# The stage that prepares self-attention's inputs: row normalisation of a later batch moved from a batch's head to between its key and query stacks

### What does this kernel compute?

```python
x = x + _L0_xattn_ref(_layernorm(x), ctx_1024, ctx_1024, mask, ...)   # x1
x = x + _L0_ffn_ref(_layernorm(x), ...)
# the cross-attention ends with
    return out @ W_o.T + b_o
# _L0_ffn_ref begins with
    h = _rms(x, n1_w)
    heads = lambda w_: (h @ w_.T).reshape(B, T, HEADS, HD).transpose(0, 2, 1, 3)
    q = _rms(heads(wq), qn_w)
    k = _rms(heads(wk), kn_w)
    v = heads(wv)
```

### What was edited?

Within batch b, `rows_xn` and `rows_nat` now work on batch b + 2 and stand on VectorE behind `head_squares`, ahead of the copies of the stacks; `outputs` now works on b + 3 and follows them. TensorE transposes `nat` of b + 2 between the stacks of keys and those of queries, and begins a batch with `project_out`. ScalarE copies those transposes (`rows_copies`) behind the key stacks and `head_root`, ahead of the query stacks. GpSimd's root for `rows_nat` follows its two subtractions. What the loop's first batch needs is done ahead of the loop, the counts of the semaphores follow, and the amount of work is the same. The diff, with the counts of the storing queue left out:

```diff
--- before.py
+++ after.py
@@ -1136,12 +1136,14 @@
     BY_DVE = 4
     PAIRS = H // 2
     M_U, S_U = 2 * TT + 2 * PAIRS // BY_DVE, 2 * KT + TT + 2 * (PAIRS - PAIRS // BY_DVE)
-    M_FIRST, S_FIRST = 3 * TT, 2 * KT + TT
+    M_FIRST, S_FIRST = 3 * TT, 4 * KT + TT
     INPUTS = 16 + LOAD_OUTPUTS
 
+    STACKS = PAIRS - PAIRS // BY_DVE
+
 
     M_ENDING = (M_FIRST + (B - 2) * M_U, M_FIRST + (B - 1) * M_U - TT)
-    S_ENDING = (S_FIRST + (B - 2) * S_U, S_FIRST + (B - 1) * S_U)
+    S_ENDING = (S_FIRST + (B - 2) * S_U, S_FIRST + (B - 1) * S_U - 2 * KT)
     with ExitStack() as ctx:
         m = Memory(nc, ctx, sems, "inputs", banks)
         sb, sem = m.sb, m.sem
...
@@ -1259,14 +1262,15 @@
             root(0, ln_in, ln_out, ln_ms[:], ln_rs[:], half[:, 0:TT])
             root(0, rms_in, rms_out, rms_ms[:], rms_rs[:], half[:, 0:TT])
             root(1, ln_in, ln_out, ln_ms[:], ln_rs[:], half[:, 0:TT])
+            root(1, rms_in, rms_out, rms_ms[:], rms_rs[:], half[:, 0:TT])
             def roots_of_batch(b, u, left):
 
-                if left > 0:
-                    root(b + 1, rms_in, rms_out, rms_ms[:], rms_rs[:], half[:, 0:TT])
                 if left > 1:
                     root(b + 2, ln_in, ln_out, ln_ms[:], ln_rs[:], half[:, 0:TT])
 
                 subtract_parts(pool, q_part, queries[u], Q_BLOCKS, q_split, waits_apart, b)
+                if left > 1:
+                    root(b + 2, rms_in, rms_out, rms_ms[:], rms_rs[:], half[:, 0:TT])
 
             with pool.Fori(0, B // 2 - 1) as pair:
                 for u in range(2):
@@ -1318,29 +1322,31 @@
             sr.wait_released(sr.n)
             project_qkv(sr, mr)
             project_out(mr, 1)
+            pe.wait_ge(nat_ready, 2)
+            transposed(sr, nat)
+            sr.wait_released(sr.n)
             assert (sr.n, mr.n) == (S_FIRST, M_FIRST)
-            def stacks_of_batch(b, sr, mr):
+            def stacks_of_batch(b, sr, mr, more=False):
                 wait_split(pe, k_split, b)
                 stacks(sr, mr, k_nat)
+                if more:
+                    pe.wait_ge(nat_ready, b + 3)
+                    transposed(sr, nat)
                 wait_split(pe, q_split, b)
                 stacks(sr, mr, q_nat)
 
             with pe.Fori(0, B - 2) as b:
                 sr = later_ring(pe, m.s_banks, s_sems, S_U, S_FIRST, b)
                 mr = later_ring(pe, m.m_banks, m_sems, M_U, M_FIRST, b)
-                pe.wait_ge(nat_ready, b + 2)
-                transposed(sr, nat)
                 project_out(mr, b + 2)
 
-                sr.wait_released(sr.n)
+                sr.wait_released(-STACKS)
                 project_qkv(sr, mr)
-                stacks_of_batch(b, sr, mr)
+                stacks_of_batch(b, sr, mr, True)
                 sr.end(), mr.end()
             sr = last_ring(pe, m.s_banks, s_sems, S_ENDING[0])
             mr = last_ring(pe, m.m_banks, m_sems, M_ENDING[0])
-            pe.wait_ge(nat_ready, B)
-            transposed(sr, nat)
-            sr.wait_released(sr.n)
+            sr.wait_released(-STACKS)
             project_qkv(sr, mr)
             stacks_of_batch(B - 2, sr, mr)
             assert (sr.base + sr.n, mr.base + mr.n) == (S_ENDING[1], M_ENDING[1])
@@ -1380,10 +1386,9 @@
             rows_copies(sr)
             queries_and_keys(sr, 0)
             head_root(0)
+            rows_copies(sr)
             def split_of_batch(sr, b, u, left):
 
-                if left > 0:
-                    rows_copies(sr)
                 act.wait_ge(keys_ready, b + 1)
                 for part in range(3):
                     cast_part(act, k_part, keys[u], K_BLOCKS, part, k_split, b)
@@ -1523,14 +1530,12 @@
             head_squares(v, 2 * KT + TT)
             outputs(1)
             rows_x1(v, mr, 1)
+            rows_xn(v, 1)
+            rows_nat(v, 1)
+            outputs(2)
             v.end()
-            def rows_of_batch(v, mr, b, u, left, uses):
-
-                if left > 1:
-                    outputs(b + 2)
-                if left > 0:
-                    rows_xn(v, b + 1)
-                    rows_nat(v, b + 1)
+            def rows_of_batch(v, mr, b, u, left, uses, more=False):
+
                 dve.wait_ge(qk_copied, b * TT + TT)
                 head_roots(v, b)
                 head_norm(v, u, 1, keys_ready)
@@ -1541,23 +1546,37 @@
                 if left > 0:
                     values(mr, b + 1)
                     head_squares(v, uses)
+                if left > 1:
+                    rows_xn(v, b + 2)
+                    rows_nat(v, b + 2)
+                if more:
+                    outputs(b + 3)
 
                 dve.wait_ge(k_stored, 16 * b + 16)
                 stacks(mr, k_stack)
                 dve.wait_ge(q_stored, 16 * b + 16)
                 stacks(mr, q_stack)
 
-            with dve.Fori(0, B // 2 - 1) as pair:
...
```

More of the change, by code:

```diff
@@ L1212, in _ @@
             store_x1(1)
+            store_xn(1)
             sp.dma_start(experts["w_lo"].bitcast(F32), scr["ffn"]).then_inc(experts["split_dma"], 16)
@@ L1220, in _, with store_stacks @@
             sp.dma_start(experts["gate_w"], gate_t).then_inc(experts["w_dma"], 16)
-            def store_stacks(b, m_done, s_done):
+            def store_stacks(b, m_done, s_keys, s_queries):
                 sp.wait_ge(m_sems[1], m_done + (PAIRS // BY_DVE + N_M))
                 apart(sp, waits_apart)
-                sp.wait_ge(s_sems[1], s_done + (PAIRS - PAIRS // BY_DVE + N_S))
+                sp.wait_ge(s_sems[1], s_keys + (STACKS + N_S))
                 sp.dma_start(scr["ks"][b], k_stack[:].rearrange("p (g h) n -> p g (h n)", g=NG)).then_inc(k_stored, 16)
@@ L1229, in store_stacks @@
                 apart(sp, waits_apart)
-                sp.wait_ge(s_sems[1], s_done + (2 * (PAIRS - PAIRS // BY_DVE) + N_S))
+                sp.wait_ge(s_sems[1], s_queries + (STACKS + N_S))
                 sp.dma_start(scr["qs"][b], q_stack[:].rearrange("p (g h) n -> p g (h n)", g=NG)).then_inc(q_stored, 16)
             def store_batch(b, more):
-                store_xn(b + 1)
                 store_x1(b + 2, more)
                 store_values(b + 1, b * M_U + (M_FIRST + 2 * TT))
-                store_stacks(b, b * M_U + (M_FIRST + 2 * TT), b * S_U + (S_FIRST + 2 * KT + TT))
+                store_xn(b + 2)
+                store_stacks(b, b * M_U + (M_FIRST + 2 * TT), b * S_U + (S_FIRST + TT),
+                             b * S_U + (S_FIRST + TT + STACKS + 2 * KT))
             sp.wait_ge(rden_stored, 16 * B)
@@ L1242, in _ @@
             store_batch(B - 3, False)
-            store_xn(B - 1)
             store_values(B - 1, M_ENDING[0] + TT)
-            store_stacks(B - 2, M_ENDING[0] + TT, S_ENDING[0] + 2 * KT + TT)
-            store_stacks(B - 1, M_ENDING[1], S_ENDING[1])
+            store_stacks(B - 2, M_ENDING[0] + TT, S_ENDING[0] + TT, S_ENDING[0] + TT + STACKS)
+            store_stacks(B - 1, M_ENDING[1], S_ENDING[1], S_ENDING[1] + STACKS)
             for stored in (x1_stored, xn_stored, q_stored, k_stored, v_stored):
@@ L1515, in head_norm @@
                     ins.then_inc(ready, 1) if tt == TT - 1 else v.step(ins)
-            v, mr = Chain(dve, dve_steps, 36, 0), Ring(dve, m.m_banks, m_sems, M_U, 0)
+            v, mr = Chain(dve, dve_steps, 47, 0), Ring(dve, m.m_banks, m_sems, M_U, 0)
             outputs(0)
@@ L1548, in rows_of_batch, with ring_and_steps @@
                 stacks(mr, q_stack)
-            with dve.Fori(0, B // 2 - 1) as pair:
+            def ring_and_steps(b):
+                v, mr = Chain(dve, dve_steps, 38, b), later_ring(dve, m.m_banks, m_sems, M_U, M_FIRST, b)
+                v.base = b * v.per + 47
+                return v, mr
+            with dve.Fori(0, (B - 4) // 2) as pair:
                 for u in range(2):
                     b = pair * 2 + u
-                    v, mr = Chain(dve, dve_steps, 38, b), later_ring(dve, m.m_banks, m_sems, M_U, M_FIRST, b)
-                    v.base = b * v.per + 36
-                    rows_of_batch(v, mr, b, u, 2, b * S_U + (S_FIRST + 2 * KT + TT))
+                    v, mr = ring_and_steps(b)
+                    rows_of_batch(v, mr, b, u, 2, b * S_U + (S_FIRST + TT), True)
                     v.end(), mr.end()
+            for b in (B - 4, B - 3):
+                v, mr = ring_and_steps(b)
+                rows_of_batch(v, mr, b, b % 2, 2, b * S_U + (S_FIRST + TT), b == B - 4)
+                v.end(), mr.end()
             v, mr = Chain(dve, dve_steps, 0, 0), last_ring(dve, m.m_banks, m_sems, M_ENDING[0])
-            v.base = (B - 2) * 38 + 36
+            v.base = (B - 2) * 38 + 47
             for u in range(2):
-                rows_of_batch(v, mr, B - 2 + u, u, 1 - u, S_ENDING[0] + 2 * KT + TT)
+                rows_of_batch(v, mr, B - 2 + u, u, 1 - u, S_ENDING[0] + TT)
 SELF_MAXIMA = [(hh, tt) for tt in range(TT) for hh in range(HG)]
```

### Where does the old version spend its time?

The page is one execution under the profiler, slowest core; times in us unless marked ns, Lnnn a source line. Parts: engine busy times, 40 slices in busy tenths (PEclk is TensorE's granted clock), DMA queues, the critical chain, the costliest instruction groups (busy, mean ns, idle before and its releaser), DMA issues. The chain is left out here.

```text
span 3017.9 us, 48749 instructions
## 1 busy us (share of the span) xinstructions
PE 2564.3 (85%) x15934; PEld 1497.3 (50%) x15934; DVE 1977.6 (66%) x4762; ACT 1699.5 (56%) x3085; POOL 147.7 (5%) x127
## 2 busy tenths in 40 slices
PE   5888799988898888888865666499997999999999
PEld 4666533333333333333224555344444788888787
DVE  3554789889889999899425666488886443433342
ACT  3554167777777777777724777566664222222222
POOL 2111100000000000000001111300000000000000
PEclk9999689999999999999967888699998999999999
DMA  5889563344333333343016443444344011111100
GB/s 202 321 311 318 155 153 67 68 75 76 72 82 68 68 68 68 72 76 80 9 47 218 158 149 118 110 108 108 99 112 115 22 35 35 35 35 35 35 7 8
DMA packets 102785, 301.61 MB, mean 100 GB/s; under 512 B 25012, under 2 KB 43236, under 8 KB 98660
## 3 DMA queue, kind: packets, MB, share of 16 engines
q1 hardware_dynamic: 97635, 284.88, 34.5%
q0 software_dynamic: 5008, 14.96, 1.5%
HBM read 174.74 MB, written 122.55 MB: 99 GB/s over the span
## 5 line engine op out<-in xcount | busy, mean ns | idle before, releaser
L1014 ACT ACTIVATE cross_probs<-psum 128x512 f32<-128x512 f32 (+1 forms) x1664 | 866.1, 602 | 315.3 <-PE psum L889 314.4
L1041 DVE TENSOR_REDUCE cross_mx<-psum 128x1 f32<-128x512 f32 x1536 | 952.9, 682 | 88.4 <-PE psum L874 69.1
L889 PE MATMUL psum<-cross_q_stack,cross_k_stack 50*128 50x512 f32 (+1 forms) x1248 | 473.1, 459 | 90.9 <-ACT cross_probs L1014 86.9
L874 PE MATMUL psum<-cross_k_stack,cross_q_stack 50*128 50x512 f32 (+1 forms) x1536 | 476.7, 411 | 0.7 <-DVE cross_mx L1041 0.7
L889 PEld LDWEIGHTS psum<-cross_q_stack,cross_k_stack 50*128 50x128 f32 (+1 forms) x1248 | 206.9, 185 | 512.3 <-ACT cross_probs L1014 457.0
L2048 ACT ACTIVATE expert_h<-psum 128x512 f32<-128x512 f32 x192 | 114.9, 598 | 437.0 <-PE psum L1977 436.9
L908 PE MATMUL psum<-cross_probs,cross_v_aug 128*17 128x512 f32 (+1 forms) x2496 | 339.8, 617 | 0.0
L1788 DVE CUSTOM_DVE_ANT_0 self_junk<-psum,causal_q 128x128 bf16<-128x128 f32 (+3 forms) x534 | 242.3, 487 | 37.1 <-PE psum L1671 23.5
L874 PEld LDWEIGHTS psum<-cross_k_stack,cross_q_stack 50*128 50x128 f32 x1536 | 235.3, 189 | 10.6 <-DVE cross_mx L1041 7.4
L1770 ACT ACTIVATE self_probs<-psum 128x256 f32<-128x256 f32 (+3 forms) x512 | 187.9, 446 | 70.5 <-PE psum L1735 69.3
L1986 PE MATMUL psum<-kept_down_w,expert_h 128*128 128x192 f32 x1024 | 178.9, 333 | 8.1 <-DVE expert_acc L2161 8.0
(11 more groups left out here) (197 smaller groups left out, 3751.3 us busy)
## 6 DMA issues: line engine op xcount, KB each, us to landing
cross_k_stack<-scratch_k SPq DMA_DIRECT2D x144, 200.2 KB, 7.1
scratch_k<-prep_k_part SPq DMA_DIRECT2D x32, 801.0 KB, 9.4
scratch_q<-prep_q_stack SPq DMA_DIRECT2D x8, 2048.0 KB, 13.6
prep_mask_b<-mask POOLq DMA_DIRECT2D x9, 1601.0 KB, 7.1
scratch_v<-prep_v_aug SPq DMA_DIRECT2D x8, 1768.0 KB, 7.9
self_k_stack<-scratch_ks SPq DMA_DIRECT2D x36, 384.0 KB, 4.0
self_q_stack<-scratch_qs SPq DMA_DIRECT2D x36, 384.0 KB, 4.8
prep_ctx_sb<-ctx_t SPq DMA_DIRECT2D x8, 1601.0 KB, 16.8
```

Source lines behind the costliest of these rows:

```text
L874: last = mm(out, q_stack[g][half(e), r, t * P:(t + 1) * P], k_stack[g][half(e), r, lo:lo + w], start=not masked, stop=True, skip_group_che ...
L889: mm(bank[0:r, :], k_stack[g][half(hh), hh // 2, j * P:j * P + r], q_stack[g][half(hh), hh // 2, :], start=not masked, stop=True, skip_gro ...
L1014: act.activation(probs[0:r, step % SLOTS, hh, :], bank[0:r, :], ACT.Exp)\
L1041: dve.tensor_reduce(mx[:, tt * HG + 2 * pair + e, c:c + 1], bank[:, 0:WIDE], AX.X, ALU.max)\
```

### What were the times without the change?

| what | value |
|---|---|
| time, median of 3 | 3019.22 us (3018.92 to 3020.79) |
| profiled execution | 3019.63 us, its span 3017.9 us |
| TensorE busy | 2564.3 us (85%) |
| VectorE busy | 1977.6 us (66%) |
| ScalarE busy | 1699.5 us (56%) |
| GpSimd busy | 147.7 us (5%) |
| mean granted TensorE clock | 0.939 of full speed |

### What was expected?

A loop of waits across engines, none full, sets the 41.00 us period; 7.08 us out less 1.20 given back leaves 5.9 a batch, six batches 35 us, hence 2984 us, 2973 to 3000 in 8 cases of 10.

### Did it help?

New time over old: 0.9886, so faster.

The changed kernel took 2988.26 us (median of 4, 2977.68 to 2999.20), the kernel before 3020.01 us (median of 4, 3018.92 to 3022.05): a ratio of 0.9886, 95% interval 0.9858 to 0.9915, so it is faster by 1.1%, 32 us. The prediction was 2984 us.

What follows compares the result with a forecast made beforehand.

Steps and rivals of the forecast that it cites:

- The main cause: VectorE's head of the batch: taking its 7.08 us out of the loop of waits cuts the 41.00 us period to about 35.
- The moved work would be nearly hidden: Behind head_squares on VectorE: the 7.08 us of work lands where VectorE otherwise idles 7.05 us before the query stacks.
- What was given back: ScalarE's chain ahead of the query stacks: two copies of transposed rows, 0.60 us each, cost 1.20 us a batch.
- Batch 0 keeps its head: Ahead of the loop: batch 0's head still runs there, so no gain was counted; six later batches gain 5.9 us each.
- The sum: Whole kernel: 7.08 - 1.20 = 5.9 us a batch, six batches gain 35 us, 2984 us predicted.
- The strongest case against it: Between stacks: late rows and late-emptied key stacks return all 7.08 us, copies lose 1.20 a batch: 3026 us; slower, chance 0.04.

### Why was the prediction right, and where its terms were off?

**The main cause.** The change is faster because VectorE's serial work on rows was taken out of a loop of waits that set the period of the stage, and put where VectorE had been idle. No engine was full: in a window of 42.00 us the busiest, ScalarE, worked 28.67 us. The loop ran from the last copy of a query stack through VectorE's head of the batch (outputs, rows, 7.08 us) to the heads, from there through the splits of the keys on ScalarE and VectorE and those of the queries on ScalarE and GpSimd to the key stacks, and on to the query stacks. The prediction named the splits without saying which come last. It is those of the queries: ScalarE takes its key stacks in order behind its last cast of queries, which waited for GpSimd; the key stacks follow at 1714.92 us. The kernel before, ScalarE and TensorE:

```profile
1713.96 1.06 ACT L247 ACTIVATE inputs_q_nat<-inputs_qk 128x1024 bf16<-128x1024 f32 x1 [1.25 <-POOL inputs_qk L260]
...
1717.76 5.43 PE L1096 MATMUL psum<-identb,inputs_q_nat 128*96 128x128 bf16 x64
```

With the work out of the head, six periods of the stage fell from 245.6 to 213.4 us, a mean of 40.93 to 35.57. That is the mechanism that was predicted, and two runs bear it out. With only the division of the outputs put back into the head (1.21 us), the five periods that hold it grew by 0.8 us on average. With VectorE's work left moved, but the transposes and the copies of the rows put back at the head of the batch, the whole gain stayed and more: 2968.95 us against 2981.02 for the changed kernel on the same chip. So it is VectorE's part of the change that gains. TensorE's granted clock rose along with it, from 0.83 to 0.86 in most periods, and TensorE's busy time for a batch fell from 27.65 to 26.89 us; no run separates what part of the gain that is, but 0.8 us is small against 5.4.

**The moved work would be nearly hidden in VectorE's idle time ahead of the query stacks: right in the main.** VectorE idled 7.05 us there before and 1.05 us after, in the batches looked at, though TensorE now waits 0.41 us for the rows.

**What was given back: too small.** The prediction put it at 1.20 us a batch, the two copies of transposed rows on ScalarE; TensorE's transposes, which moved with them, it counted at nothing. In the trace the time from the first key stack copy to the end of VectorE's stacks grew by 3.17 us in one batch (7.53 to 10.70), and by 2.0 in the batch ahead of it (9.55, from 1638.88 to 1648.43). What holds it is TensorE: its stream has eight transposes of rows (2.36 us) and the wait for them (0.41 us) ahead of all transposes of queries, which began 2.84 us behind the key stacks before (1714.92 to 1717.76) and 5.61 after, in both of these batches (1674.01 to 1679.62 in the one shown); ScalarE idles 0.84 us before it gets the first query stack. The two batches differ in how long TensorE then took for the queries: 5.79 us where the granted clock was 0.61, and 4.64 us where it was 0.76. With the transposes and copies back at the head of the batch, the whole time was 7.82 us. Part of it came back elsewhere: from the casts of the keys to the key stacks it was 22.97 us before and 22.49 us after. The sum of six also holds one division of outputs too many, since the seventh batch has none at its head (the period that leads to it took 39.83 us before, the one ahead of that 40.97). The gain for a batch came out as 5.4 us on average where 5.9 was predicted, for six batches 32.2 us and not 35.

**"Batch 0 keeps its head": wrong by 7.1 us.** The prediction counted nothing for what now stands ahead of the loop, since the same operations run there. Their order changed: before, the division of the outputs of batch 2 stood ahead of the rows of batch 1, and VectorE waited 9.83 us for their loads with that work undone. With the order put back ahead of the loop alone, the wait was 7.88 us where the changed kernel on the same chip had 0.74, the first head came 6.8 us later, and the kernel took 2987.91 us against 2981.02. This term made up for the one above: the stage as a whole gained 39.2 us where 35 were predicted.

**The sum.** 2984 us was predicted and 2988.26 measured; when both kernels ran again the ratio was the same, 0.9885 (0.9848 to 0.9923). That the two come so close is in part luck: six batches gained 3 us less than predicted, the part ahead of the loop 7 us that the prediction did not have, and of the stage's 39 us 7 are missing in the medians. Where these 7 us went is not shown, since of each kernel only one execution in a set was traced; in the traced pair all that is missing lies outside the stage. In the changed kernel's first trace the stages ahead of it took 14.3 us longer than before, but when the same kernel ran again they took 4.1 us less than before (the stage began at 1557.7 and at 1539.3 us; before, at 1543.4): so that is not the change. TensorE's granted clock was lower for longer there in the first trace (0.73 against 0.88 from 1480 to 1500 us, 0.50 against 0.59 from 1520 to 1540), which is the likely cause. The stages behind it took 1071 us in the one trace of before and 1075 and 1076 in the two of the changed kernel (1072 to 1075 in the three variants of it). Whether these some 4 us belong to the change stays open; no run separates them.

**The strongest case against it** was that the rows would be ready late and hold TensorE and ScalarE between the stacks, and that the key stacks that VectorE empties late would hold the query stacks. The first came true only in part: TensorE waited 0.41 us for the rows in the batch shown, so there was no margin, but little was lost. The second did not: VectorE copied its two key stacks only at 1678.39 us, 4.38 us behind ScalarE's first, but TensorE was at the transposes of rows by then and went on to those of the queries without a pause.

### What carries over to other kernels?

Where no engine is full and the batches come at a fixed period, follow the loop of waits through one batch and look at what an engine does in order ahead of the first instruction that another engine waits for; what is not needed there belongs where that engine idles, and counts for most of its duration (5.4 of 7.08 us here). Move only the engine's work that stands in the loop: moving its consumers along, TensorE's transposes and ScalarE's copies, came with about 2 us more for a batch here. In a prologue, put the work whose inputs are at hand ahead of an operation that waits for a load.

### What was not expected of the hardware?

A GpSimd operation held up a VectorE operation. The first of four reductions of squares (`inputs_junk`), 0.41 to 0.42 us otherwise, took 2.10 us in six of the eight batches of the changed kernel, when GpSimd was subtracting query parts, and in the batch shown it ended 0.28 us behind GpSimd. In the changed kernel's timelines of GpSimd and VectorE:

```profile
1667.49 2.13 POOL L260 TENSOR_TENSOR inputs_qk<-inputs_qk,inputs_q_nat 128x1024 f32<-128x1024 f32 x1 [7.70 <-ACT inputs_q_nat L247]
1670.89 2.12 POOL L260 TENSOR_TENSOR inputs_qk<-inputs_qk,inputs_q_nat 128x1024 f32<-128x1024 f32 x1 [1.27 <-ACT inputs_q_nat L247]
1671.19 2.10 DVE L1465 CUSTOM_DVE_ANT_0 inputs_junk<-inputs_xn 128x256 bf16<-128x256 f32 x1 [0.19 <-DVE inputs_xn L1460]
```

The second subtraction ran from 1670.89 to 1673.01, the reduction from 1671.19 to 1673.29. The Trainium skill, "SBUF — State Buffer", section "SBUF: two separate sides", says that a VectorE operation with two inputs in SBUF and a GpSimd operation that reads SBUF need the same pair of ports, that whichever starts first holds it for its whole instruction, and that the other blocks. The trace agrees: the reduction reads `xn` twice, began second and ended after GpSimd. The move brought these two together (before, this reduction took at most 0.43 us); it makes the rows later by 1.7 us, more than the 0.41 us that TensorE waited for them. Six times 1.7 us is also about what VectorE's busy time grew by, 8.8 us.

TensorE's granted clock differed from batch to batch in the changed kernel. While the query stacks were transposed it was 0.76, 0.61, 0.78 and 0.60 in four batches one after the other, windows of equal length (busy time, clock, DMA share, GB/s):

```profile
1643.00:1650.00 7.00, 6.87 (x76) 0.76 0.64 197
1678.50:1685.50 7.00, 6.87 (x70) 0.61 0.67 213
1715.00:1722.00 7.00, 6.88 (x75) 0.78 0.65 206
1750.00:1757.00 7.00, 6.87 (x71) 0.60 0.65 204
```

The periods alternate with it: the four from 1612.91 to 1756.41 us are 35.5, 36.3, 35.4 and 36.3 us. Over whole periods the clock was 0.86 in the second, third and fourth of them, so what differs is where in the period the low stretch falls. In the kernel before the clock was 0.77 in the like windows of four batches.
